# A one-pass vision layer: two engines take the steps of a turn in another order

### Which function is being tuned?

```python
h = restored_patches @ dense_w + dense_b            # 16 images x 1024 tokens x 256
h = concatenate([cls_tok, h], axis=1)
X = layernorm(h)
Q, K, V = rope(X @ W_Q), rope(X @ W_K), X @ W_V
h = h + (einsum('bqd,bkd->bqk', Q, K) * decay) @ V
n = layernorm(h)
probs = softmax(n @ router_w.T)                     # top 2 of 8, renormalized
for e in range(8):
    out = out + combine[:, e:e+1] * (gelu(n @ w1[e] + b1[e]) @ w2[e] + b2[e])
```

### What does the change do?

VectorE's order at the end of a turn becomes: score mask, two state updates, low half of the next inputs, the other updates, places and row numbers of the block two before, moments of the next block; the squared key scale is taken after the rotation of the queries, in the turn that uses it. GpSimd takes the next pixels' low half directly behind the rotated keys, ahead of the second half of the scatter, and issues the first half of the scatter ahead of the inverse deviation of the next block's first norm.

```diff
 # VectorE, one turn
                 if lives(i, j, 0):
                     rotate(i, j, 1)
+                    take_key_scale(i, j)
...
                 if lives(i, j, 0):
                     masked(i, j)
-                if lives(i, j, 1):
-                    first_moments(image(i, j, 1), parity(j, 1))
-                if lives(i, j, -2):
-                    places(both(i, j, -3), j)
-                    keep_ends(image(i, j, -2), j)
-                    output_rows(image(i, j, -2), j)
                 if lives(i, j, 0):
                     states(i, j, state_tiles(j)[:2])
                 if lives(i, j, 1):
                     low_a(image(i, j, 1), parity(j, 1))
                 if lives(i, j, 0):
                     states(i, j, state_tiles(j)[2:])
+                if lives(i, j, -2):
+                    places(both(i, j, -3), j)
+                    keep_ends(image(i, j, -2), j)
+                    output_rows(image(i, j, -2), j)
                 if lives(i, j, 1):
-                    take_key_scale(image(i, j, 1), parity(j, 1))
+                    first_moments(image(i, j, 1), parity(j, 1))
 # GpSimd, one turn
                 if lives(i, j, 0):
                     rotate(i, j, 0)
+                if lives(i, j, 1):
+                    low_x(image(i, j, 1), parity(j, 1))
...
                 if lives(i, j, -3):
                     scatter(image(i, j, -3), parity(j, -3), range(TILES // 2, TILES))
-                if lives(i, j, 1) and not first_turn(i, j):
-                    low_x(image(i, j, 1), parity(j, 1))
                 if lives(i, j, 0) and not first_turn(i, j):
                     rotate(i, j, 1)
                 if lives(i, j, -1):
                     inverse_deviation(1, TILES, both(i, j, -2), rstd[1])
+                if lives(i, j, -2):
+                    scatter(image(i, j, -2), j, range(TILES // 2))
                 if lives(i, j, 1):
                     inverse_deviation(0, TILES, both(i, j, 0), first_rstd[:, parity(j, 1), :])
-                if lives(i, j, -2):
-                    scatter(image(i, j, -2), j, range(TILES // 2))
```

More of the change, by code:

```diff
@@ L975, in _ @@
             dve.tensor_copy(rec[:, 1, 0, AT_ROW:AT_ROW + 1].bitcast(U32), cls_row_sb[:, :]).then_inc(begun, 1)
-            take_key_scale(0, 0)
             dve.wait_ge(cls_qkv, 3)
@@ L1170, in turn @@
                     rotate(i, j, 0)
+                if lives(i, j, 1):
+                    low_x(image(i, j, 1), parity(j, 1))
                 if first_turn(i, j):
-                    low_x(0, 1)
                     rotate(i, j, 1)
```

### What did one profiled run look like?

How to read it: one execution, slowest core, us unless ns; L and a number is a source line. 1 busy time by engine, 2 the same in 40 slices (tenths; PEclk the granted TensorE clock), 3 DMA queues, 4 the chain that set the end, 5 groups by cost and what they waited for, 6 DMA issues and landing times. The chain is left out here.

```text
span 1580.2 us, 30653 instructions
## 1 busy us (share of the span) xinstructions
PE 1390.8 (88%) x8818; PEld 1225.2 (78%) x8819; DVE 1024.1 (65%) x3065; ACT 763.7 (48%) x1464; POOL 1028.5 (65%) x850
## 2 busy tenths in 40 slices
PE   6999999999999999999999994498899999899992
PEld 5888888888888888888888883386787787787882
DVE  4677777777777777678678675554555555555551
ACT  2142332432422423323324331586888887888871
POOL 2436566566665565665665655257888888888887
PEclk9999999999999999999999996699999999999996
DMA  7512122122222212221221213567888888888875
GB/s 253 161 55 80 60 82 82 58 86 75 73 78 68 82 69 68 82 82 55 86 78 61 87 46 136 188 130 123 148 148 142 150 146 143 149 147 143 153 116 64
DMA packets 99266, 167.22 MB, mean 106 GB/s; under 512 B 15344, under 2 KB 75424, under 8 KB 98848
## 3 DMA queue, kind: packets, MB, share of 16 engines
q0 software_dynamic: 53824, 73.47, 25.4%
q1 hardware_dynamic: 45408, 93.34, 19.5%
HBM read 67.00 MB, written 99.76 MB: 106 GB/s over the span
## 5 line engine op out<-in xcount | busy, mean ns | idle before, releaser
L1519 POOL DMA_INDIRECT out<-raw,row_of x288 | 444.7, 1544 | 124.3 <-issue 65.9
L1150 POOL DMA_INDIRECT records<-rec,place_of x256 | 251.6, 983 | 81.6 <-issue 72.8
L1347 PE MATMUL pair<-every,g_hi 128*128 x1152 | 226.4, 288 | 52.6 <-DVE y_full L1475 51.8
L655 ACT ACTIVATE kt_sb<-pair,key_scale 128x256 f32<-128x256 f32 x128 | 50.2, 475 | 426.5 <-PE pair L473 426.5
L1347 PEld LDWEIGHTS pair<-every,g_hi 128*128 128x128 f32 x1152 | 183.8, 190 | 81.6 <-issue 81.4
L1328 PE MATMUL pair<-x_hi,w_sb 128*128 128x512 f32 x576 | 198.6, 406 | 0.0
L1466 DVE TENSOR_TENSOR g_lo<-pair,g_hi 128x512 fp32r<-128x512 f32 x144 | 92.8, 686 | 126.9 <-ACT g_hi L1399 126.9
L1347 PE MATMUL pair<-every,g_lo 128*128 x576 | 163.6, 284 | 0.0
L1408 ACT ACTIVATE raw<-y_full,share 128x256 f32<-128x256 f32 x288 | 123.1, 497 | 58.9 <-DVE y_full L1475 58.3
L396 PE MATMUL pair<-a_hi,qkv_lo 128*128 128x512 f32 x256 | 114.2, 446 | 39.3 <-DVE z_sb L812 29.6
L1119 POOL TENSOR_SCALAR var_eps<-moments 128x4 f32<-128x4 f32 (+1 forms) x66 | 15.0, 227 | 205.3 <-DVE moments L746 205.3
(11 more groups left out here) (181 smaller groups left out, 3456.5 us busy)
## 6 DMA issues: line engine op xcount, KB each, us to landing
x_in<-records SPq DMA_DIRECT2D x72, 544.0 KB, 4.6
x_sb<-x_fm SPq DMA_DIRECT2D x32, 512.0 KB, 3.3
out<-r_sb SPq DMA_DIRECT2D x32, 512.0 KB, 3.3
records<-pad SPq DMA_DIRECT2D x15, 544.0 KB, 4.6
out<-raw,row_of POOLq DMA_INDIRECT x288, 4.0
records<-rec,place_of POOLq DMA_INDIRECT x258, 2.5
raw<-w SPq DMA_DIRECT2D x16, 256.0 KB, 5.3
rope_sb<-rope SPq DMA_DIRECT2D x1, 2048.0 KB, 8.3
```

Source lines behind the costliest of these rows:

```text
L1150: pool.indirect_dma_start(records, bass.IndirectOffsetOnAxis(ap=place_of[:, j, n, c:c + 1], axis=0), rec[:, j, c, :], None).then_inc(scatt ...
L1347: mm = pe.matmul(dst, x[:, o, k, c * P:(c + 1) * P], w, start=(n == 0), stop=(n == 3 * KC - 1))
L1519: pool.indirect_dma_start(out, bass.IndirectOffsetOnAxis(ap=row_of[:, j, c:c + 1], axis=0), y_sb[:, j, c, :], None, compute_op=ALU.add).th ...
```

### What were the times without the change?

| what | value |
|---|---|
| median of three runs | 1584.27 us (1577.55 to 1586.44) |
| profiled execution; its span | 1582.01 us; 1580.2 us |
| busy in the span: TensorE, VectorE, GpSimd, ScalarE | 88%, 65%, 65%, 48% |
| mean turn between 400 and 800 us (starts of the pixels' low half, 415.4 to 792.0, 13 turns) | 28.97 us |
| GpSimd: rotated keys or queries (two operations) | 2.5 us each |
| GpSimd: one inverse deviation (two operations) | 1.3 us |
| VectorE: one state update; low half of the inputs; moments of a block | 0.69; 1.28; 2.0 us |
| VectorE: places, up to the row numbers | 1.0 us |

### What happened to the run time?

About level: a run takes 0.3% more time than it did.

The changed kernel takes 1588.57 us (median of 20 runs, 1584.08 to 1590.39) where the kernel before takes 1583.82 us (20 runs): a ratio of 1.003, interval 1.0019 to 1.0041. It is slower by about 5 us; a gain of 10 us had been forecast. The profiled execution took 1584.61 us, with a span of 1582.8 us.

A forecast was written before the change was run, and what follows sets the result against it. TensorE's waits set the first phase's pace; removing them saves about 41 us (1543 us), but GpSimd's string leaves 0.3 us in some 28 turns, 8 us, plus 1 to 2 us per first turn: 1574 us, 8 in 10 between 1556 and 1590.

The forecast's parts named there:

- what the earlier state updates save: TensorE's waits ahead of the keys, about 1.4 us of a turn, would go; 30 turns give back about 41 us.
- GpSimd's unbroken string: GpSimd from the scatter's first half to the rotated queries: 19.1 us without a break, moving TensorE's wait to the scores.
- The rival that it sets the turn: Follow-up rival, no chance given: VectorE's router steps, stretched beside GpSimd, delay the queries' tables and pixels' product, closing the turn.
- the string's hand-overs: Passing work between engines along GpSimd's string of stores, pixels and rotations: about 0.2 us in all.
- GpSimd's loop: From one scores to the next: 29.0 us with four state updates, 28.3 with three, 28.7 mean against 28.97.
- strongest way to the slower side: GpSimd's string has 0.6 us more gaps and hand-overs: turn 29.3 us, about 1594 us; no chance of its own.
- the first turns, which scatter nothing: First-phase turns without scatter stores on GpSimd: each keeps 1 to 2 us of the gain.

### Why was the prediction wrong?

**The main cause.** The forecast was 1574 us, 10 us faster; measured were 1588.57, inside its range of 1556 to 1590 but slower than the kernel before. The order of the places gave the gain away. With places and row numbers behind all state updates, GpSimd may start its string of stores, inverse deviation, key rotation, pixels, stores and query rotation only 9.75 us after the scores began, and that string, 19.6 us with its hand-overs, ends just as the next scores want the queries. The turn stayed at 28.97 us in the mean (a pair took 57.95), which is what it had been. With nothing but the places put back, directly behind the mask, the row numbers came 4.1 us after the scores began and the kernel took 1533.58 us instead of 1588.57.

**Right: what the earlier state updates save.** The forecast said that TensorE's stand ahead of the keys, about 1.4 us of a turn with its weight load, would go, and that without any other limit the kernel would take 1543 us. The waits for state reads did vanish from the trace after. The run with the places put back, where the scores no longer wait for the queries, took 1533.58 us, 48 us less than the kernel before on the same chip (1581.54). The sum had 41 us (30 turns of 20.0 / 14 us are rather 43) and had priced the waits ahead of the keys alone; those of the pixels' product for the queries' tables, 4.7 us in 14 turns before and so some 10 us in 30, are gone there too.

**Right: where it would go.** That GpSimd's unbroken string moves the wait from the keys to the scores is borne out: in the kernel after, the queries' rotation ended at 655.46 us with no wait since the first store, and the scores began 0.06 us later. The larger part of TensorE's waits stood one step earlier, where the pixels' product wants the queries' tables from VectorE (11.4 us between 400 and 800 us, against 5.6 for the scores), which the forecast did not name; that path ended just ahead of the string. The rival that it sets the turn (VectorE's router steps stretched beside GpSimd) fell. With the pixels moved two stores later, about 2 us of the stretch went away, the scores waited 1.24 us for the queries, and the kernel still took 1586.59 us, with turns as long at a granted clock of 0.94 as at 1.00.

**Wrong: the string's hand-overs, sized at 0.2 us, so that 0.3 us of each turn was to be left.** The forecast added up GpSimd's loop, from one start of the scores to the next, to 29.0 us in turns with four state updates and 28.3 with three; it measured 29.35 and 28.6. The row numbers came at 9.75 us where 9.9 had been added up, and the work on the string was 18.7 us (636.75 to 655.46), near the sum's 18.9. The miss is one term: from the end of the row-number write to the first store's start passed 0.83 us (635.92 to 636.75), and 0.83 again where the places were put back (624.70 to 625.53). The sum's 1.27 us for a store already holds about 0.3 us of issue. Counted to the first store's end (637.82), where it does not matter when that store is said to begin, the hand-over took 1.90 - 1.27 = 0.63 us beyond the price of the store; with 0.06 us from the queries to the scores, hand-overs were 0.7 us and not 0.2. That ate the 0.3 us a turn, all of the 8 us that the forecast kept. The forecast had named this as its strongest way to the slower side, with 0.6 us more of gaps and hand-overs, a turn of 29.3 us and 1594 us; about 0.35 us came, and a mean turn of 28.97. In the kernel before, such a store mostly followed other GpSimd work, and the hand-over was hidden behind it; its last turns, where GpSimd waited for the row numbers, show the same 0.83 us (946.47 to 947.30), and the forecast did not use that row. Why the hand-over takes so long no run shows.

**Where the further few us come from.** The profiled spans differ by 2.6 us. Two places show a loss. One store in each kernel was issued 2.2 us late at about 520 us: before, GpSimd had slack and the pair of turns around it took 58.6 us, like the pair ahead of it (the pair behind took 57.1); after, the scores waited 4.08 us for the queries and two turns took 61.4 us, 3.5 more than a pair takes. These are the two rows of the timeline after:

```profile
520.65 0.97 POOL L1147 DMA_INDIRECT records<-rec,place_of  x1 [2.22 <-issue]
...
537.98 2.98 PE L466 MATMUL pair<-q_sb,k_sb 128*128 128x128 f32 x16 [4.08 <-POOL q_sb L1139]
```

And the last turn, which has no pixels to prepare, is short before (25.1 us) and not after (28.7), since the string with its eight stores runs on; most of that is won back until the second phase starts, 1.75 us later than before (999.37 and 1001.12). The start had gained 2 us, where the forecast kept 1 to 2 us for each of the first turns, which scatter nothing: the first scores began at 51.16 us instead of 53.18, the third were 3.7 us ahead, and the turn behind them gave 1.7 us back. The remaining 0.9 us between the spans and the other 2 us between the medians are not placed in a trace.

**What the other half did.** GpSimd's reordering alone took 1588.42 us, VectorE's alone 1664.81 us. With places last, the pixels' low half has to come early, because the pixels' product stands ahead of the scores: undoing that one move in the changed kernel cost some 41 us. Whether GpSimd's new order is still needed once the places stand behind the mask no run shows.

### What carries over to other kernels?

When steps of an engine are put in another order, follow each step that moves back to the engine that waits for it, and add up that engine's work from there to the next thing the bottleneck needs. A step that starts a long string elsewhere (here 1.0 us of places ahead of 19.6 us of GpSimd) belongs in the first idle moment, even ahead of steps that the bottleneck wants directly, if these must wait for data anyway. In such a loop a hand-over between engines counts fully: read it from a place in the trace where the receiver really stood idle.

### What did the runs show of the hardware?

VectorE's small router steps were stretched while GpSimd ran its elementwise operations. In the changed kernel one comparison of 128x32 elements, 0.18 us alone, took 2.38 us and ended when GpSimd's pixels did (both timelines, 645.51 to 647.89 and 645.50 to 647.84):

```profile
645.50 2.34 POOL L1126 TENSOR_TENSOR pixels_lo<-x_sb,pixels_hi 128x1024 fp32r<-128x1024 f32 x1
```

```profile
644.36 1.22 DVE L870 TENSOR_TENSOR hit<-iota_sb,idxf 128x32 f32<-128x32 f32 x1
645.51 2.38 DVE L871 TENSOR_TENSOR hit<-iota_sb,idxf 128x32 f32<-128x32 f32 x1
...
653.62 1.41 DVE L742 BATCH_NORM_STATS2 stats<-h 128x6 f32<-128x256 f32 x4
```

Four statistics steps, which read one tensor each, ran in their usual 1.41 us beside the queries' rotation. The Trainium skill, "GPSIMD Engine Reference", Key points, says that GpSimd shares its SBUF interfaces with VectorE and that they contend where a VectorE instruction has two SBUF inputs or runs in a 2-port mode. The trace agrees for the comparisons, which have two such inputs: GpSimd's side was no longer than usual (2.34 us, median 2.36 before) and VectorE's bore the wait. For the cast, 0.17 us in undisturbed turns and 0.90 in the mean, no run here shows in which mode it ran.

The first store of a turn began 0.81 to 0.85 us after the end of the row-number write wherever GpSimd stood idle for it, in the kernels before and after and in the runs with the places put back, with the pixels two stores later and with GpSimd's order alone. GpSimd's spans are rough in a trace, so where that time goes is open.

TensorE's granted clock fell in some stretches of every kernel here (mean 0.94 to 0.98 between 400 and 800 us). In the run with the pixels put back (columns: the stretch, its us, each engine's busy us, granted clock, DMA):

```profile
614.00:621.20 7.20, 4.16 (x20) 3.32 (x18) 6.82 (x22) 0.00 (x0) 6.26 (x6) 1.00 0.21 77
621.20:626.00 4.80, 4.70 (x33) 4.66 (x33) 0.97 (x6) 0.00 (x0) 3.55 (x4) 0.64 0.32 109
...
652.00:655.20 3.20, 3.09 (x31) 3.08 (x31) 2.46 (x10) 0.00 (x0) 3.12 (x5) 1.00 0.48 164
```

Behind the wait of 3.14 us the pixels' product ran at a mean granted clock of 0.64 of 2.4 GHz, a mixture of that level and 1.2 GHz, and took 4.46 us; in the next turn, behind a shorter wait of 0.92 us, it ran at 1.00 and took 2.92 (652.11 to 655.03). A long wait was not needed for it: in the kernel before, the queries' product ran at a mean granted clock of 0.55 between 643.30 and 646.80, in a turn whose waits of TensorE were 0.75 and 0.28 us, and took 4.44 us (642.40 to 646.84); in the kernel after it ran at 1.00 in one turn and took 2.85 (641.91 to 644.76). So such a stretch made a product about 1.5 us longer in both places; what brings it on is not shown.
